# Four loads of 32 rows in place of one that repeats them, and a signal of its own for the second

### Which function is being tuned?

```
x = x + einsum('bct,bcd->bdt', x, weights[cond])          # layer 0, by batch
H = einsum('btd,od->bto', x, W)                           # layer 1: W is 1024 x 1024
xa = einsum('btd,brd->btr', x, A[adapter])                # 128 x 16
delta = einsum('btr,bor->bto', xa, Bm[adapter]) * s[adapter]
x = x + H + delta
```

### Which lines change?

`load_b` issues four transfers, each of the same 32 rows into another 32 rows of the buffer, in place of one with a repeating view. The semaphore of a buffer thus rises by 64 for each pair and not by 16, and TensorE waits for that. The last reader of `b_sel[1]` raises a new semaphore, `lr21_done`, and SP issues the load for batch 1 behind this one, directly behind the load for batch 0 and ahead of the store of Z11, and no longer behind the end of product 6. The loads at the start go through `load_b` as well.

```
+        lr21_done = sem("lr21_done")
...
             def load_b(adapters, j):
-                rows = b_scratch[bass.ds(adapters[j], 1), :, :, j * HALF:j * HALF + O]
-                sp.dma_start(b_sel[j][:, :].bitcast(F32),
-                             rows.rearrange("a v r o -> a (v r) o").to_broadcast([4, 2 * R, O])
-                             ).then_inc(b_sel_loaded[j], 16)
+                rows = b_scratch[bass.ds(adapters[j], 1), :, :, j * HALF:j * HALF + O].rearrange("a v r o -> (a v r) o")
+                for g in range(4):
+                    sp.dma_start(b_sel[j][32 * g:32 * (g + 1), :].bitcast(F32), rows).then_inc(b_sel_loaded[j], 16)
...
                     sp.wait_ge(lr12_done, p + 1)
                     load_b(adapters, 0)
+                    sp.wait_ge(lr21_done, p + 1)
+                    load_b(adapters, 1)
                 sp.wait_ge(out_act_ready, 2 * p + 1)
                 store(row, Z11)
-                if loads:
-                    sp.wait_ge(prod_done, 7 * p + 7)
-                    load_b(adapters, 1)
...
-                pe.wait_ge(b_sel_loaded[0], 16 * (p + 1))
+                pe.wait_ge(b_sel_loaded[0], 64 * (p + 1))
...
-                pe.wait_ge(b_sel_loaded[1], 16 * (p + 1))
+                pe.wait_ge(b_sel_loaded[1], 64 * (p + 1))
...
-                low_rank(a_ps[slot], 1, 1)
+                low_rank(a_ps[slot], 1, 1).then_inc(lr21_done, 1)
```

### What did one profiled run look like?

One profiled execution on the slowest core, in us unless ns is written; L12 is line 12 of the kernel. 1 busy time (PEld: TensorE's weight loads), 2 busy tenths in 40 slices (PEclk: granted clock), 3 DMA queues, 4 the chain that ended last, 5 costly groups with the idle time before them and its releaser, 6 DMA issues.

```text
span 1633.0 us, 28238 instructions
## 1 busy us (share of the span) xinstructions
PE 1556.8 (95%) x8448; PEld 1252.9 (77%) x8448; DVE 902.1 (55%) x1163; ACT 627.8 (38%) x1224; POOL 522.1 (32%) x470
## 2 busy tenths in 40 slices
PE   3689999999999999999999999999999999999999
PEld 2478777787877877887787787788788777787887
DVE  6546546456556555556555465555556555555553
ACT  3334334343344333343343343343333333333342
POOL 8323323233233233233233233233233233233230
PEclk9799999999999999999999999999999999999999
DMA  5454454454554544554554544544544544544542
GB/s 183 117 151 136 138 160 130 132 150 128 156 150 129 154 140 135 159 145 132 156 148 127 157 136 136 163 139 135 160 142 134 158 138 136 160 140 135 158 144 81
DMA packets 111264, 232.95 MB, mean 143 GB/s; under 512 B 10003, under 2 KB 42773, under 8 KB 111253
## 3 DMA queue, kind: packets, MB, share of 16 engines
q1 hardware_dynamic: 111252, 232.82, 49.3%
HBM read 164.10 MB, written 68.68 MB: 143 GB/s over the span
## 4 chain that ended last, share of the span: by engine, by line
PE 62%; DMA 35%; POOL 1%; issue 1%; SPq 1%; DVE 0%; ACT 0%; DVEq 0%; POOLq 0%
DMA b_sel<-b_scratch 34%; PE a_ps L264 30%; PE b_ps L264 15%; PE c_ps L264 4%; PE a_ps L281 3%; PE out_ps L289 2%; PE out_ps L291 2%; PE out_ps L290 2%; PE xa_ps L275 2%; PE b_ps L281 1%; DMA b_scratch<-z_parts 1%; DMA cond_sb<-cond_dram 0%; POOL z_parts L677 0%; DMA arena<-w_t_dram 0%; PE c_ps L281 0%
## 5 line engine op out<-in xcount | busy, mean ns | idle before, releaser
L264 PE MATMUL a_ps<-w_parts,x_hi 128*128 128x512 f32 x2048 | 637.9, 393 | 18.3 <-DVE x_lo L509 18.3
L264 PEld LDWEIGHTS a_ps<-w_parts,x_hi 128*128 128x128 f32 x2048 | 387.6, 189 | 97.7 <-DVE x_lo L509 19.0
L264 PE MATMUL a_ps<-w_parts,x_lo 128*128 128x512 f32 x1024 | 401.4, 392 | 0.0
L264 PE MATMUL b_ps<-w_parts,x_hi 128*128 128x512 f32 x1024 | 324.5, 398 | 3.5 <-DVE x_lo L509 3.5
L509 DVE TENSOR_TENSOR x_lo<-x_sum,x_hi 128x512 fp32r<-128x512 f32 x256 | 252.1, 985 | 131.2 <-ACT x_hi L391 131.2
L645 POOL TENSOR_TENSOR wc_raw<-wc_raw,ident 128x128 f32<-128x128 f32 x128 | 63.5, 515 | 594.5 <-DMA wc_raw<-cond_w_dram 594.5
L264 PEld LDWEIGHTS b_ps<-w_parts,x_hi 128*128 128x128 f32 x1024 | 188.0, 188 | 52.2 <-issue 12.5
L264 PEld LDWEIGHTS a_ps<-w_parts,x_lo 128*128 128x128 f32 x1024 | 194.4, 190 | 41.2
L403 ACT CAST z_parts<-m 128x512 fp32r<-128x512 f32 x128 | 79.5, 621 | 337.2 <-DVE m L523 337.2
L264 PE MATMUL b_ps<-w_parts,x_lo 128*128 128x512 f32 x512 | 199.9, 390 | 0.0
L650 POOL TENSOR_TENSOR wc_lo<-wc_raw,wc_hi 128x256 fp32r<-128x256 f32 x64 | 47.5, 742 | 418.9 <-ACT wc_hi L434 418.9
(11 more groups left out here) (55 smaller groups left out, 1953.2 us busy)
## 6 DMA issues: line engine op xcount, KB each, us to landing
b_sel<-b_scratch SPq DMA_DIRECT2D x128, 512.0 KB
out_dram<-arena SPq DMA_DIRECT2D x256, 256.0 KB, 10.1
x_raw<-x_t_dram SPq DMA_DIRECT2D x32, 1024.0 KB, 11.7
arena<-x_t_dram SPq DMA_DIRECT2D x32, 1024.0 KB, 12.0
a_sel<-a_t_dram SPq DMA_DIRECT2D x128, 128.0 KB, 8.3
wc_raw<-cond_w_dram SPq DMA_DIRECT2D x128, 64.0 KB, 5.8
arena<-w_t_dram SPq DMA_DIRECT2D x4, 1024.0 KB, 7.3
b_scratch<-z_parts SPq DMA_DIRECT2D x6, 256.0 KB
```

The source lines that it names most:

```text
L264: mm = nc.tensor.matmul(bank[:, :], lhs[s][:, t], w_parts[s][:, v, k, :], start=OPENS[s] and k == 0 and v == 0 and lhs is x_hi, stop=k == ...
```

### How fast was the old version?

| | us |
|---|---|
| median of three runs | 1627.97 (1624.23 to 1633.49) |
| the profiled execution, its own time | 1634.84 |
| its span, first to last instruction | 1633.0 |
| TensorE busy in it | 1556.8 (95%) |
| VectorE, ScalarE, GpSimd busy | 902.1, 627.8, 522.1 |
| share of the DMA queue's packets in the time of 16 engines | 49.3% |
| granted clock of TensorE, mean (1 is 2.4 GHz) | 0.988 |

### Faster or slower?

New time over old: 0.969, so faster.

The changed kernel takes 1580.26 us (median of four runs, 1579.42 to 1581.64), the kernel before 1630.73 in the runs beside it (1624.23 to 1639.09). The ratio is 0.969 with a 95% interval of 0.964 to 0.974. Forecast were 1578 in a range of 1570 to 1594. The profiled execution of the new kernel took 1581.05 us.

A forecast was written before the change was run, and what follows sets the result against it. TensorE, busy 1556.8 of 1633.0 us, was taken as the bound, losing time to late `b_sel` loads. From 1634.84 us, 46.6 in the steps and 10.4 at the start came off, giving 1578; range 1570 to 1594.

The forecast's parts named there:

- 46.6 us in the steps: In the 62 steps: all fall to 23.90 us, winning back 46.6 us of wait, refill and lower clock.
- The four engines: Old `b_sel` loads: DMA share 0.26 means 4 of 16 engines, 82 GB/s, so two loads need 12.8 us.
- Issue cost: SP's queue: 0.46 us for each new load, 3.7 us for eight a step (5.2 at the upper end).
- the moved wait: SP's earlier issue for the second batch: the new wait passes while the first four issue; `x` moves by nothing.
- Landing: Split `b_sel` loads in a step: 2 to 4 us from issue, leaving 4 to 9 us of slack.
- Rival 1: Every step: the last split load lands 13.6 us after issue, steps end 0.9 us later, 1691 us in all; chance 0.03.
- The start, 10.4 us: First pair's `b_sel` loads: second load in at about 50.5 instead of 60.92, saving 10.4 us; bounds 2 and 14.5 us.
- The sum: Whole kernel: 1634.84 - 46.6 - 10.4 = 1577.8, so 1578 us.
- the 6.9 us: Old kernel's profiled execution: 6.9 us over the runs' median of 1627.97, not taken off the forecast.

The follow-up runs named there:

- the split alone: Against the changed kernel, the second batch's load goes back behind product 6 and the store of Z11, still as four loads of 32 rows; 1580.21 us, ratio 0.968.

### Why was the prediction right, and where a term was off?

- **46.6 us in the steps.** 1528.41 - 1481.79 = 46.6. The step of 23.90 us, which the prediction took from the nine undisturbed steps of before, is now every step. Reading the loss from the step times and not from the listed waits (31.7 us, of which 31.7 - 4.13 = 27.6 lie in the steps) was what made the sum: refill and lower clock went with the waits, as assumed. One reading was off: the waits of the steps were said to lie between 0 and 2 us, and the one in the first step is 2.97.
- **The four engines.** Shown by the shares (0.26, then 0.63 and 0.94; 0.13 with a count of 2, 0.53 with a count of 8) and by the load of 128 rows, which is as large and as many as the old one and lands in 4.3 us. The page's count of small packets says the same to within one packet (below).
- **Issue cost and the moved wait.** 3.7 us for eight were forecast, 3.65 to 3.71 measured; `x` was forecast to move by nothing and moved by 0.05 us. Moving the wait cost nothing, but the runs show that it was not needed either; the prediction gave no share to either part, and the split alone has the whole.
- **Landing.** 2 to 4 us taken, 2.7 the median, but 5.1 the longest; slack covered it. The long landings of `a_sel` were put down to the backlog of the four engines, and with that gone its median fell from 8.3 to 5.0 only. Rival 1, a landing of 13.6 us, fell with it. From which landing on it would have decided was not tried.
- **The start, 10.4 us: too much.** The pair of profiles gives 78.36 - 71.18 = 7.2. The start of the new kernel:

```profile
44.85 3.65 SPq L169 DMA_DIRECT2D b_sel<-b_scratch  x8
```

```profile
49.26 0.47 PE L280 MATMUL c_ps<-b_sel,xa_t 128*128 128x512 f32 x1 [2.50 <-DMA b_sel<-b_scratch]
...
52.28 0.77 PE L280 MATMUL a_ps<-b_sel,xa_t 128*128 128x512 f32 x1 [2.55 <-DMA b_sel<-b_scratch]
...
57.52 0.62 PE L263 MATMUL b_ps<-w_parts,x_hi 128*128 128x512 f32 x2
...
62.83 0.73 PE L263 MATMUL a_ps<-w_parts,x_hi 128*128 128x512 f32 x2 [1.28 <-DVE x_lo L508]
...
67.51 0.74 PE L263 MATMUL a_ps<-w_parts,x_hi 128*128 128x512 f32 x2 [0.67 <-DVE x_lo L508]
```

  Three terms. The second load's last part was issued at 48.13 and landed 4.01 us later (chain of waits), where the shortest landing of `a_sel`, 2.1 us, had been put in: 52.28 in place of 50.5 is 1.8 us. Whether the seven parts ahead of it held it up, or the load of `x` issued 0.4 us behind it, was not separated; in the split alone, with the same start, this matmul comes at 51.14. Product 4 ran at the lower clock until later, 0.4 us. And 1.1 us came back behind the start of product 6: 0.8 us at 67.51, where the wait of 0.67 us for `x_lo` did not exist before, and 0.3 us around the first of the final products. Both follow a VectorE operation of 1.77 us (`z_parts`, at 62.70) that took 0.68 in the start of before and now lies beside POOL's sums for the second pair. That these sums make it slower is likely, but was not tried. Two executions with the same start code (the change, the split alone) reach the second cut at 71.18 and 69.42, so terms of less than 2 us, these three among them, are one execution's account.
- **The sum** with 7.2 in place of 10.4 is 1634.84 - 46.6 - 7.2 = 1581.0, and the profiled execution took 1581.05; both terms are measured on this pair, so this says only that nothing else changed. Not taking off the 6.9 us by which the profiled execution of before stood above its median was right: the new runs lie within 2.2 us of one another, those of before within 15, which fits the reading that what differed was how often a load came late.

### What carries over to other kernels?

Before costing a wait for a transfer, look at the share of the DMA engines while that transfer is alone: a share near a small whole number of sixteenths (here 0.13, 0.26 and 0.53 for 2, 4 and 8) suggests that the transfer runs on that many engines, and then its form comes before its size or its issue time. Price such waits by step time against undisturbed steps, because refill and clock come on top of what the list of waits shows. Where a load must repeat rows, issue the copies as loads of their own whose outermost count gives them all engines, as 16 and 32 did here, or store the copies and load them as 128 rows.

### What did the runs show of the hardware?

The number of engines of a DMA can be counted on the page. These lines are of the kernel before, of the change, of the two loads of 64 rows, of the loads of 16 rows and of the one load of 128 rows:

```profile
DMA packets 111264, 232.95 MB, mean 143 GB/s; under 512 B 10003, under 2 KB 42773, under 8 KB 111253
```

```profile
DMA packets 118944, 232.99 MB, mean 148 GB/s; under 512 B 17682, under 2 KB 50452, under 8 KB 118932
```

```profile
DMA packets 111263, 232.95 MB, mean 99 GB/s; under 512 B 10002, under 2 KB 42772, under 8 KB 111252
```

```profile
DMA packets 127136, 233.02 MB, mean 147 GB/s; under 512 B 25874, under 2 KB 58644, under 8 KB 127124
```

```profile
DMA packets 115247, 237.67 MB, mean 149 GB/s; under 512 B 11682, under 2 KB 44452, under 8 KB 115236
```
